# Second attention: values of two head pairs at once, mixing with still output weights, key and query weight parts made early

**Profile.** How to read it: one execution, slowest core, us unless ns; L and a number is a source line. 1 busy time by engine, 2 the same in 40 slices (tenths; PEclk the granted TensorE clock), 3 DMA queues, 4 the chain that set the end, 5 groups by cost and what they waited for, 6 DMA issues and landing times. The chain is left out here.

```text
span 1390.9 us, 26533 instructions
## 1 busy us (share of the span) xinstructions
PE 1304.0 (94%) x9904; PEld 688.7 (50%) x9904; DVE 1027.2 (74%) x1819; ACT 753.9 (54%) x1254; POOL 684.5 (49%) x525
## 2 busy tenths in 40 slices
PE   5889999999999987989999999999999999999897
PEld 3763222222222245555655655555555655655554
DVE  7767888888888865876766766776766776766768
ACT  5476777877777874334444444444444444443343
POOL 4101150100001010658788787777788788788671
PEclk9899999999999999999999999999999999999998
DMA  1522400000000000000000000000000000000000
GB/s 36 179 101 80 133 20 1 2 1 1 1 1 1 2 1 1 1 1 1 1 1 1 2 0 2 1 1 2 1 1 1 1 1 1 1 1 1 8 9 16
DMA packets 18172, 21.58 MB, mean 16 GB/s; under 512 B 7784, under 2 KB 15872, under 8 KB 16512
## 3 DMA queue, kind: packets, MB, share of 16 engines
q1 hardware_dynamic: 18048, 19.88, 4.4%
HBM read 14.63 MB, written 5.24 MB: 14 GB/s over the span
## 5 line engine op out<-in xcount | busy, mean ns | idle before, releaser
L1751 POOL TENSOR_TENSOR acc<-acc,prob 128x1024 f32<-128x1024 f32 (+3 forms) x250 | 493.4, 1974 | 86.4 <-ACT prob L1945 51.0
L2008 DVE TENSOR_REDUCE part_max<-psum 128x1 f32<-128x512 f32 (+3 forms) x640 | 353.9, 604 | 148.4 <-PE psum L1789 75.5
L1945 ACT ACTIVATE prob<-psum 128x1024 f32<-128x1024 f32 (+3 forms) x274 | 242.9, 897 | 287.4 <-PE psum L1840 279.5
L679 DVE TENSOR_SCALAR w<-psum 128x512 f32<-128x512 f32 x472 | 304.6, 686 | 59.3 <-PE psum L536 47.6
L630 ACT ACTIVATE w<-psum 128x512 f32<-128x512 f32 x552 | 293.9, 601 | 85.9 <-PE psum L536 85.6
L556 PE MATMUL psum<-w,v_cols 128*32 128x512 f32 x2048 | 273.7, 607 | 0.0
L1859 PE MATMUL psum<-prob,v_pair 128*64 128x512 f32 (+3 forms) x1280 | 250.2, 532 | 0.6 <-POOL prob L1719 0.6
L1837 PE MATMUL psum<-q_hi,k_hi 64*128 64x512 f32 (+3 forms) x640 | 135.5, 408 | 29.0 <-DVE part_max L2008 13.5
L1859 PEld LDWEIGHTS psum<-prob,v_pair 128*64 128x64 f32 x1280 | 87.6, 137 | 144.9 <-issue 133.8
L1784 PE MATMUL psum<-k_hi,q_hi 64*128 64x512 f32 (+3 forms) x640 | 135.5, 411 | 5.7 <-DVE part_max L2008 2.4
L1837 PE MATMUL psum<-q_lo,k_hi 64*128 64x512 f32 (+3 forms) x640 | 123.5, 366 | 0.0
(11 more groups left out here) (305 smaller groups left out, 1455.8 us busy)
## 6 DMA issues: line engine op xcount, KB each, us to landing
q_rows<-q_dram SPq DMA_DIRECT2D x12, 256.0 KB
k_rows<-k_dram SPq DMA_DIRECT2D x3, 1024.0 KB
x<-in_L_attn_x SPq DMA_DIRECT2D x4, 256.0 KB, 4.0
mask<-in_L_ffn_attention_mask SPq DMA_DIRECT2D x1, 1024.0 KB, 6.4
q_dram<-x_high SPq DMA_DIRECT2D x1, 1024.0 KB, 6.8
q_dram<-x_low SPq DMA_DIRECT2D x1, 1024.0 KB, 7.1
k_dram<-q_rows SPq DMA_DIRECT2D x1, 1024.0 KB, 9.3
k_dram<-k_rows SPq DMA_DIRECT2D x1, 1024.0 KB, 6.2
```

Of the source, the lines that this page charges most:

```text
L679: nc.vector.tensor_scalar(w[:, s % WR, 2 * m + 1, :], pair_bank[n % RING][1], 0.0, None, ALU.max)\
L1751: nc.gpsimd.tensor_tensor(sums, sums, prob[:, s % PR, :, q0:C], ALU.add).then_inc(summed, 1)
L1945: last = nc.scalar.activation(prob[:, s % PR, :, q0:C], sh.psum[:, first:first + 2, q0:C], ACT.Exp, scale=SCALE)
L2008: free(nc.vector.tensor_reduce(part_max[:, m, i, c:c + 1], src[m][:, 0:cols], AX_X, ALU.max), unit, m)
```

**Old kernel.**

- time, median of 3: 1392.21 us (1391.16 to 1393.44)
- profiled execution: time, span: 1392.85 us, 1390.9 us
- granted TensorE clock, mean: 0.986
- busy: PE, DVE, ACT, POOL: 1304.0, 1027.2, 753.9, 684.5 us
- L1859 weighing, L1837 and L1840 scores, PE busy: 250.2; 135.5 + 123.5 + 123.2 and 122.9 us
- L1751 POOL sums of exponentials: 493.4 us
- L2008 DVE row maxima: 353.9 us

**Reference program.**

```python
xn = _layernorm(x)
q = einsum('bsm,hmd->bshd', xn, W_Q) + b_Q        # k, v alike
scores = einsum('bqhd,bkhd->bhqk', q, k) / sqrt(64)
pattern = softmax(where(causal, scores, -inf))
z = einsum('bhqk,bkhd->bqhd', pattern, v)
s = einsum('bqhd,hdm->bqm', z, W_O) + b_O
g = silu(_L1_ffn_ref(xn, ...))
x = x + s * g
```

**Change tried.** Values: one unit makes the values of two pairs (256 columns) for 512 tokens, with three fp32r products per 128 tokens from the high and low parts of xn and W_V; it takes two banks, and ScalarE copies each. `VALUES` places these units. GpSimd makes the low part of W_V at the start of `attention1`, ScalarE the high part. Mixing: for pairs 0 to 6 the output weights are the loaded operand and z is streamed, 512 columns at once, into a sum that has output channels on partitions (`mixed_T`); for the last pair the sum is transposed back (`base` units), multiplied by the gate and added to x, and the last pair is mixed as before and added too. Parts of W_K and W_Q: made in the first attention (32 small copies on ScalarE, two subtractions on GpSimd), no more in `between`.

```diff
                  if s % T == DIVIDE and s >= T or s in AFTER and AFTER[s][1] in DVE_FULL or s < G * T and s % T == 12]
         ON_ACT = [2 * s + 1 for s in SPARE]
+        PIECES = 2 * H
+        PIECE_AT = [s for s in range(9 * T, 12 * T) if s not in SPARE and s % T not in (LAG - 1, LAG, DIVIDE - 1)][:PIECES]
...
                 pool.wait_ge(scaled, 2 * c + 2)
                 join_normal(nc, sh, c, normed)
+                if c == NC - 2:
+                    pool.wait_ge(high_parted, PIECES)
+                    for m in range(2):
+                        nc.gpsimd.tensor_tensor(sh.w_low[:, m, :, :], sh.w_heads[:, m, :, :],
+                                                sh.w_high[:, m, :, :].bitcast(F32), ALU.subtract)
...
                 nc.scalar.copy(sh.o_sb[:, :], out_bank[turn % 2]).then_inc(out_copied, 1)
 
+            def high_part(n):
+                m, h = divmod(n, H)
+                if n == 0:
+                    act.wait_ge(sh.second_loaded, SECOND)
+                nc.scalar.copy(sh.w_high[:, m, h, :], sh.w_heads[:, m, h, :]).then_inc(high_parted, 1)
+
...
                 if kt == LAG - 1 and turn:
                     copy_out(turn - 1)
+                if s in PIECE_AT:
+                    high_part(PIECE_AT.index(s))
...
             gate(2, 1)
             gate(2, 2)
-            act.wait_ge(sh.second_loaded, SECOND)
-            nc.scalar.copy(sh.w_high[:, :, :, :], sh.w_heads[:, 0:2, :, :]).then_inc(w_high_done, 1)
...
             multiply(2, 1)
             multiply(2, 2)
-            dve.wait_ge(w_high_done, 1)
-            nc.vector.tensor_tensor(sh.w_low[:, :, :, :], sh.w_heads[:, 0:2, :, :],
-                                    sh.w_high[:, :, :, :].bitcast(F32), ALU.subtract)
...
                     [("project", 0, 3), ("turn", 0, 2), ("mix", 0, 0)],
                     [("value", 0, 3), ("project", 1, 0)]]
-        WHOLE = [[("value", 0, 2)],
-                 [("value", 0, 3), ("mix", -1, 3)],
+        WHOLE = [[],
+                 [("mix", -1, 3)],
                  [("mix", 0, 0), ("turn", 0, 2)],
                  [("project", 1, 0)],
                  [("project", 1, 1)],
                  [("turn", 0, 3), ("mix", 0, 1)],
-                 [("project", 1, 2), ("value", 1, 0)],
+                 [("project", 1, 2)],
                  [("mix", 0, 2), ("turn", 1, 0)],
-                 [("value", 1, 1)],
+                 [],
                  [("project", 1, 3), ("turn", 1, 1)]]
+        VALUES = [{0: 2, 1: 3}, {7: 0, 8: 1}]
+
+        BASES = {0: 0, 3: 1, 4: 2, 5: 3}
...
             if k < len(STARTING):
                 return STARTING[k]
-            return [(kind, k // LAPS + ahead, c) for kind, ahead, c in WHOLE[k % LAPS] if k // LAPS + ahead < NP]
+            hp, at = divmod(k, LAPS)
+            first = hp + hp % 2
+            values = [("value", first, VALUES[hp % 2][at])] if at in VALUES[hp % 2] and first < NP else []
+            bases = [("base", hp, BASES[at])] if hp == NP - 1 and at in BASES else []
+            return bases + values + [(kind, hp + ahead, c) for kind, ahead, c in WHOLE[at] if hp + ahead < NP]
...
         LAST = [("total", FINAL, None), ("mix", NP - 1, NC - 1)]
         HALVES = 2
-        TH = TC // HALVES
         UNIT = BEFORE + [u for k in range(GROUPS) for u in units_of(k)] + LAST
         AT = {u: n for n, u in enumerate(UNIT)}
-        WIDE = ("scores", "maximum", "project")
+        WIDE = ("scores", "maximum", "project", "value")
...
 
         wo, row_o, causal, ident_b, ones_r, own_tile = sh.wo, sh.row_o, sh.causal, sh.ident_b, sh.ones_r, sh.own_tile
+        wv_high, wv_low = (sb(name, [P, H * HD1], F32R) for name in ("wv_high", "wv_low"))
         bias = sb("bias", [P, 3, NP])
         q_hi = sb("q_hi", [P, S], F32R)
         q_lo = sb("q_lo", [P, S], F32R)
         k_hi = [sb(f"k_hi{n}", [P, S], F32R) for n in range(2)]
         k_lo = [sb(f"k_lo{n}", [P, S], F32R) for n in range(2)]
         max_rows = sb("max_rows", [P, S], F32R)
-        v_pair = [sb(f"v_pair{n}", [P, T, P]) for n in range(2)]
+        v_both = sb("v_both", [P, 2, T, P])
+        v_pair = [v_both[:, n, :, :] for n in range(2)]
         prob = sb("prob1", [P, PR, 2, C])
         acc = sb("acc", [P, 2, 2, C])
         z = sb("z", [P, 2, C])
         part_max = sb("part_max", [P, 2, T, NC])
         neg_max = sb("neg_max", [P, 2, 2, W])
         inv = sb("inv", [P, C])
-        attn = sh.xa[:, :, 0:D]
-        bias_v = prob[:, 0, :, :].rearrange("p m c -> p (m c)").rearrange("p (n c) -> p n c", c=P)
+        mixed_T = sh.xa[:, :, :].rearrange("p t c -> p (t c)")[:, 0:S]
+        bias_column = sb("bias_column", [P, 1])
+        scratch = sb("scratch", [P, C])
...
             out_view = out[0].rearrange("(t p) d -> p t d", p=P)
             for c in range(NC - 1):
-                sp.wait_ge(result_done, c + 1)
-                sp.dma_start(out_view[:, c * TC:(c + 1) * TC, :], attn[:, c * TC:(c + 1) * TC, :]).then_inc(stored, 16)
+                unit = ("mix", NP - 1, c)
+                for b in BANKS[unit]:
+                    wait_bank(sp, unit, b)
+                sp.dma_start(out_view[:, c * TC:(c + 1) * TC, :], sh.x[:, c * TC:(c + 1) * TC, :]).then_inc(stored, 16)
             for part in range(HALVES):
                 at = slice(T - TC + part * TH, T - TC + (part + 1) * TH)
-                sp.wait_ge(result_done, NC + part)
-                sp.dma_start(out_view[:, at, :], attn[:, at, :]).then_inc(stored, 16)
+                sp.wait_ge(result_done, part + 1)
+                sp.dma_start(out_view[:, at, :], sh.x[:, at, :]).then_inc(stored, 16)
             sp.wait_ge(stored, 16 * (NC - 1 + HALVES))
 
         @block.gpsimd
         def _(pool):
             nc.gpsimd.memset(neg_max[:, :, :, :], 0.0).then_inc(consts_set, 1)
+            pool.wait_ge(bias_done, 2)
+            nc.gpsimd.tensor_tensor(wv_low[:, :], sh.w_heads[:, 2, :, :].rearrange("p h d -> p (h d)"),
+                                    wv_high[:, :].bitcast(F32), ALU.subtract).then_inc(consts_set, 1)
...
             def value(hp, c):
                 to = room_for(("value", hp, c))
+                pe.wait_ge(consts_set, 2)
+                at = slice(hp * P, (hp + 2) * P)
                 for j in range(TC):
                     t = c * TC + j
-                    last = nc.tensor.matmul(to[0][:, j * P:(j + 1) * P], sh.xnT[:, t * P:(t + 1) * P],
-                                            sh.w_heads[:, 2, 2 * hp:2 * hp + 2, :].rearrange("p h d -> p (h d)"),
-                                            start=True, stop=True)
+                    tokens = slice(t * P, (t + 1) * P)
+                    half = to[j // TH][:, j % TH * 2 * P:(j % TH + 1) * 2 * P]
+                    nc.tensor.matmul(half, sh.x_high[:, tokens], wv_high[:, at], start=True, stop=False)
+                    nc.tensor.matmul(half, sh.x_high[:, tokens], wv_low[:, at], start=False, stop=False)
+                    last = nc.tensor.matmul(half, sh.x_low[:, tokens], wv_high[:, at], start=False, stop=True)
...
                 to = room_for(("mix", hp, qc))
                 g = hp * NC + qc
+                if hp < NP - 1:
+                    pe.wait_ge(scaled, g + 1)
+                    nc.tensor.matmul(to[0], wo[:, hp, :], z[:, g % 2, :], start=True, stop=True).then_inc(unit_filled, 1)
+                    return
...
                 if g != FINAL:
                     last.then_inc(unit_filled, 1)
+
+            def turn_mixed(hp, qc):
+                to = room_for(("base", hp, qc))
+                wait_freed(pe, ("mix", hp - 1, qc))
+                for j in range(TC):
+                    last = nc.tensor.transpose(to[0][:, j * P:(j + 1) * P],
+                                               mixed_T[:, qc * C + j * P:qc * C + (j + 1) * P], sh.ident[:, :])
+                last.then_inc(unit_filled, 1)
...
             def mix_bias():
                 to = room_for(("bias", 0, 0))
-                pe.wait_ge(bias_done, 2)
+                pe.wait_ge(bias_done, 1)
                 for n in range(NP):
-                    last = nc.tensor.matmul(to[0][:, 0:D], bias_v[:, n, :], wo[:, n, :], start=n == 0, stop=n == NP - 1)
-                last.then_inc(unit_filled, 1)
+                    nc.tensor.matmul(to[0][:, 0:1], wo[:, n, :], bias[:, 2, n:n + 1], start=n == 0, stop=False)
+                nc.tensor.matmul(to[0][:, 0:1], row_o[0:1, :], sh.ones[0:1, 0:1], start=False, stop=True)\
+                    .then_inc(unit_filled, 1)
...
                 unit = ("value", hp, c)
                 wait_filled(act, unit)
-                free(nc.scalar.copy(v_pair[hp % 2][:, c * TC:(c + 1) * TC, :],
-                                    banks_of(unit)[0].rearrange("p (t d) -> p t d", d=P)), unit, 0)
+                for i in range(2):
+                    tiles = slice(c * TC + i * TH, c * TC + (i + 1) * TH)
+                    free(nc.scalar.copy(v_both[:, :, tiles, :],
```

(57 more changed lines are left out.)

**Effect.** About level: a run takes 0.45% less time than it did.

The kernel after takes 1385.14 us (median of 5, 1384.82 to 1386.82) against 1392.21 us: 7.07 us less, a ratio of 0.9955 with a 95% interval of 0.9944 to 0.9966. The profiled execution after took 1386.82 us, span 1384.9 us.

A forecast was written before the change was run, and what follows sets the result against it. TensorE was taken to bound the second attention (busy 288.06 of 300 us). Terms -7.1 - 3.6 + 2.0 - 0.7 = -9.4 us, with 1.4 us taken back, gave 8 us net: 1384 us, range 1379.5 to 1388.5.

The forecast's parts named there:

- Value products cost 7.1 us less on TensorE: Second attention: 32 value units of 0.99 us (31.7 us) become 16 of 1.54 us (24.6 us), 7.1 us less.
- weight loads would stay hidden: New value units: twelve weight loads leave starts 0.12 us apart; at 0.24 us the kernel would take about 1406 us.
- That saving shortens the run but for a small part: Second attention: work taken off TensorE shortens the run, apart from what turns into waits; 9.4 us becomes 8 us net.
- gave back 1.4 us for everything: Second attention: longer waits on DVE's maxima and two more DVE operations per chunk in the last lap return 1.4 us.
- Mixing as one 512-column product costs 0.13 us less, 3.6 us in all: Second attention: 28 of 32 mixing units go from 0.99 us to about 0.86 us each, 3.6 us less.
- Transposes of the sum cost 2.0 us: Mixing: the four transposes of the sum add about 0.5 us each, 2.0 us.
- The last pair gets two more VectorE operations per chunk, a cost: Last lap: two more DVE operations per chunk, counted within the 1.4 us taken back.
- Early key and query parts gain 0.7 us: Between the attentions: a conversion leaves ScalarE and a subtraction DVE; TensorE waited 0.73 us for what follows, 0.7 us less.

**Why the prediction was right in its time and wrong in several of its terms.**

The forecast was 1384 us, 8 us less, and 7.07 us less were measured (1385.14 against 1392.21 us). The sum came out near by errors of opposite sign, which is in part luck: the values gained far less than forecast, and a stall that the forecast did not have went away.

The main cause of the measured outcome: the change takes some 8 us of TensorE's work out of the value products, but in the full pairs of heads VectorE's row maxima, late behind a 3.35 us reciprocal, take much of it back. New values alone gained 2.4 us (1389.66 against 1392.04 us); with the reciprocal replaced by a copy of 0.69 us in both kernels the same new values gained about 8 us (1368.09 against 1376.60 us, known less closely, to some 4 to 5 us), and every wait for the maxima in the full pairs was gone. About as much again as the values gained came from something the change did by the way: in the last pair it put two VectorE operations instead of three ahead of the `max_rows` (the row maxima in the layout of the score products) that the next scores wait for. Only moving that operation ahead, with all work as before, gained 2.4 us (1389.65 us).

- *Value products cost 7.1 us less on TensorE.* Right, slightly low. The old units took 1.04 us in the mean where 0.99 us was read from one of them; they went to 1.57 us and from 32 to 16, about 8 us less. That weight loads would stay hidden was right: the new products start 0.12 us apart.
- *That saving shortens the run but for a small part.* This step failed. The prediction gave back 1.4 us for everything. With the new values alone, over the six full pairs 6.1 us of value work went, 3.2 us came back as waits for the maxima (11.9 to 15.1 us), and the stretch became 1.9 us shorter; the waits account for most of the difference, the rest lies in slightly longer distances between other products and was not traced further. A mean of 70% busy on VectorE hid that it is the last to be ready in two or three groups of a pair, always behind a reciprocal: reciprocal 3.36 us, scaling about 1.2 us, then maxima.
- *Mixing as one 512-column product costs 0.13 us less, 3.6 us in all.* Mis-sized. Measured 0.96 us against 0.99 us, 28 x 0.03 = 0.8 us. The 0.43 us a record was read in a row of like products (from their starts it is 0.44 us); alone behind scores the unit took 0.96 us, and 0.87 us only behind some of the value units. What the extra 0.1 us is was not traced.
- *Transposes of the sum cost 2.0 us.* Right: 0.49 to 0.59 us each, 2.3 us. So by TensorE's work the mixing part was a loss of 1.5 us. It still gained 2.2 us alone (1389.88 us), because the transposed sum made the finishing shorter on VectorE.
- *The last pair gets two more VectorE operations per chunk, a cost.* This missed the place that counts. In all there is one more, not two (four for three in the first chunks), but where the scores wait there is one less. Before, TensorE stood for 2.80 us on `max_rows` and then ran at a granted clock of 0.53 for 6.6 us, 3.1 us lost (6.6 x 0.47). After, it stood 0.59 us and the clock held. The prediction leaves out the start of the last pair, where the longest wait of the second attention was.
- *Early key and query parts gain 0.7 us.* Not told apart from nothing: with this part alone the kernel took 1390.73 us, 1.3 us less, with an interval from 2.8 us gained to 0.3 us lost. The 0.73 us wait that the term was read from is gone from its trace.

The three parts alone add up to 2.4 + 2.2 + 1.3 = 5.9 us of the 7.07 us, within what the runs resolve.

The slow operations on VectorE have a plain form: with two inputs from SBUF, the product and the sum of 512 columns took 1.92 and 2.18 us while GpSimd added exponentials, and 0.69 us each where GpSimd was idle; with one input from PSUM, 0.69 us beside GpSimd too. The Trainium skill's page "SBUF — State Buffer" (section "SBUF: two separate sides") says that VectorE, in an operation with two SBUF inputs, and a GpSimd operation that reads SBUF lock a shared port pair against each other for a whole instruction; by that rule, taking the mixed result straight from PSUM into the product with the gate takes one such operation out of the chain, and the traces before and after agree.

**What to carry to other kernels.**

Before counting work off the busiest engine as time, find the group of the schedule in which another engine is ready last, and look for what stands just ahead of it: here one reciprocal per chunk held the maxima back, and it decided whether 8 us of saved matmul work were worth 2.4 us or about 8. Look at the longest single wait of the bottleneck engine first. A wait of 2.8 us cost about as much again in clock behind it, and a change of order alone removed both, though it brought a wait of 1.70 us for other maxima and so gained 2.4 us only. And before two profiles are compared stage by stage, see which short falls of the clock each of them has: one of an estimated 1.7 us made the six full pairs here look as if nothing had been won.

**What the runs showed of the hardware.**

- The clock behind a stall. In each of the profiles with the 2.80 us wait in the last pair that ran otherwise at full clock (the kernel before, values alone, early parts alone, old values with the copy) the granted clock fell right behind it, to 0.53 over 6.6 us in two of them; in those without it (after, mixing alone, order alone) it did not fall there. The longest wait of a full pair for the maxima, 0.95 to 1.67 us, mostly left the clock alone, but not always. After one of 1.67 us in the kernel after, products of 512 columns went from 0.23 to 0.43 us apart for some 3 us:

```profile
883.62 0.50 PE L1878 MATMUL psum<-q_hi,k_hi 64*128 64x512 f32 x2 [1.67 <-DVE part_max L2052]
...
884.17 0.41 PE L1878 MATMUL psum<-q_lo,k_hi 64*128 64x512 f32 x2
884.40 0.41 PE L1881 MATMUL psum<-max_rows,ones_r 64*128 64x512 f32 x2
...
886.15 0.69 PE L1878 MATMUL psum<-q_lo,k_hi 64*128 64x512 f32 x2
886.58 0.69 PE L1881 MATMUL psum<-max_rows,ones_r 64*128 64x512 f32 x2
```

  That is the level of 1.2 GHz against that of 2.4. The Trainium skill's "TensorE: Matmul & The Clock Gate" (Part 1, "Wait — 56ns, not 53.3ns?") states starts 426.7 and 215.7 ns apart at 512 columns for the two levels; the trace has 0.43 us, as the page says, and 0.23 us, a little above it.
- Such a fall costs about 1.7 us (an estimate: 5.00 us at a granted clock of 0.66) and lands in another place from run to run: the profile before had one between the attentions and one at 1298 us, the profile after one at 550 us and one at 885 us. Two single profiles differ by that much where no cause in the code was found.
- A reciprocal of 128x512 took 3.36 us on VectorE where a copy of the same shape took 0.69 us. Replacing 31 of them by copies took the kernel before to 0.9881 of its time, some 16.5 us, though VectorE is busy only 74% of the span.
